# Retention: two key groups of packed heads instead of three, with zero-filled query halves

**Profiler page.** One profiled execution on the slowest core, in us unless ns is written; L12 is line 12 of the kernel. 1 busy time (PEld: TensorE's weight loads), 2 busy tenths in 40 slices (PEclk: granted clock), 3 DMA queues, 4 the chain that ended last, 5 costly groups with the idle time before them and its releaser, 6 DMA issues. The chain is left out here.

```text
span 3430.1 us, 38770 instructions
## 1 busy us (share of the span) xinstructions
PE 2487.2 (73%) x12628; PEld 1544.5 (45%) x12668; DVE 2347.0 (68%) x5882; ACT 1599.9 (47%) x2966; POOL 831.2 (24%) x414
## 2 busy tenths in 40 slices
PE   5967995788888886589951112688889778886457
PEld 4964663333434333389840111322222456675335
DVE  4454334499999998311268998688888699999531
ACT  3121112566666652111215774578878545554211
POOL 2000000567677774167500000000000011111022
PEclk9868997899999998689975555789999887787578
DMA  1121001202011110511200000144435400000221
GB/s 54 19 84 47 1 1 32 99 0 89 11 50 49 50 50 0 153 45 40 66 12 0 1 0 2 66 146 152 148 120 185 130 1 1 1 1 1 87 113 55
DMA packets 81797, 185.39 MB, mean 54 GB/s; under 512 B 35197, under 2 KB 52827, under 8 KB 76251
## 3 DMA queue, kind: packets, MB, share of 16 engines
q1 hardware_dynamic: 75452, 170.66, 14.7%
q0 software_dynamic: 6144, 12.25, 1.1%
HBM read 166.00 MB, written 24.77 MB: 56 GB/s over the span
## 5 line engine op out<-in xcount | busy, mean ns | idle before, releaser
L2078 POOL TENSOR_TENSOR mam_st<-mam_du,mam_b_rows 128x1536 f32<-128x1536 f32 x128 | 439.5, 3441 | 171.9 <-PE mam_ysum L2147 171.4
L2308 DVE TENSOR_TENSOR_SCAN mam_st<-mam_da,mam_st 128x512 f32<-128x512 f32 x384 | 441.1, 1204 | 35.9 <-ACT mam_da L2248 18.2
L2147 PE MATMUL mam_ysum<-mam_st,held_ident 128*128 128x512 f32 x768 | 387.0, 644 | 2.2 <-DVE mam_st L2314 2.2
L1714 ACT ACTIVATE cod_hp<-cod_up,cod_b 128x512 f32<-128x512 f32 x512 | 316.8, 704 | 81.8 <-PE cod_up L1575 81.8
L2248 ACT ACTIVATE mam_da<-mam_delta,mamw_decay 128x508 f32<-128x508 f32 x384 | 254.1, 683 | 184.6 <-DVE mam_st L2308 149.7
L2429 POOL TENSOR_TENSOR att_probs<-att_se,att_neg 128x1536 f32<-128x1536 f32 x16 | 55.1, 3444 | 927.1 <-DVE att_neg L2634 927.1
L2314 DVE TENSOR_TENSOR mam_st<-mam_st,mam_c_ps 128x1536 f32<-128x1536 f32 x128 | 224.4, 1753 | 17.1 <-PE mam_c_ps L2142 13.7
L2147 PEld LDWEIGHTS mam_ysum<-mam_st,held_ident 128*128 128x128 f32 x768 | 159.2, 207 | 169.4 <-issue 162.3
L558 DVE SCALAR_TENSOR_TENSOR held_h<-x_dn,held_gate,held_h 128x192 f32<-128x192 f32 x256 | 89.1, 411 | 182.7 <-PE x_dn L525 181.0
L2634 DVE MATCH_REPLACE8 att_neg<-att_top,att_neg 128x128 f32<-128x128 f32 x768 | 201.2, 275 | 0.2
L1856 DVE TENSOR_TENSOR cod_hp<-cod_hp,cod_gate 128x512 f32<-128x512 f32 x256 | 163.2, 679 | 46.0 <-ACT cod_hp L1714 45.5
(11 more groups left out here) (539 smaller groups left out, 5485.8 us busy)
## 6 DMA issues: line engine op xcount, KB each, us to landing
cod_wide_gates<-gate_scratch SPq DMA_DIRECT2D x128, 512.0 KB, 3.8
mam_b_rows<-b_scratch SPq DMA_DIRECT2D x32, 1024.0 KB, 7.3
slot_scratch<-in_slot_fresh SPq DMA_DIRECT2D x2, 3860.0 KB
sw_w<-in_L_w SPq DMA_DIRECT2D x1, 6144.0 KB
gr_w<-in_L_w SPq DMA_DIRECT2D x1, 5376.0 KB
gr_w<-in_L_w SPq DMA_DIRECT2D x1, 4608.0 KB
sw_w<-in_L_w SPq DMA_DIRECT2D x1, 4608.0 KB
gr_rows<-slot_scratch SPq DMA_DIRECT2D x40, 96.5 KB, 1.9
```

The source lines that it names most:

```text
L1714: nc.scalar.activation(hp[step % HOLD][:, j, :], up[u % BANKS][:], ACT.Gelu_apprx_tanh, bias=b1[:, sub * HT + f:sub * HT + f + 1]).then_in ...
L2078: nc.gpsimd.tensor_tensor(st[it % N_ST][:], du[r % 2][:], along(b_rows[:, p % RING, n % PIECE, :], 1, [P, MC, MT]), ALU.mult)\
L2147: last = nc.tensor.matmul(ysum[:, c, :], m.ident[:], st[it % N_ST][:, c, :], start=False, stop=(it % DS == DS - 1))
L2308: nc.vector.tensor_tensor_scan(fs, fa, fs, 0.0, ALU.mult, ALU.add).then_inc(scanned, 1)
```

**Old kernel.**

- time, median of 3: 3436.31 us
- span of the profiled execution: 3430.1 us
- PE busy: 2487.2 us (73%), 12628 instructions
- PEld busy: 1544.5 us (45%)
- DVE busy: 2347.0 us (68%)
- ACT busy: 1599.9 us (47%)
- POOL busy: 831.2 us (24%)
- retention stage, first projection to last addition: 51.9 to 223.5 us of the span
- mean DMA rate: 54 GB/s

**Task.**

```python
def _L0_attn_ref(x, Wq, bq, Wk, bk, Wv, bv):
    H = 12
    ...
    m, s, e = x.shape
    d = e // H
    def proj(W, b):
        y = jnp.einsum('mse,fe->msf', x, W) + b
        return y.reshape(m, s, H, d).transpose(0, 2, 1, 3)
    q = proj(Wq, bq)
    k = proj(Wk, bk)
    v = proj(Wv, bv)
    decay = _decay_mask(s, x.dtype)
    retention = jnp.einsum('mhsd,mhtd->mhst', q, k) * decay
    out = jnp.einsum('mhst,mhtd->mhsd', retention, v) + k
    mean = jnp.mean(out, axis=(2, 3), keepdims=True)
    var = jnp.var(out, axis=(2, 3), keepdims=True)
    out = (out - mean) / jnp.sqrt(var + EPS)
    return out.reshape(m, s, e)
```

**Patch.** Heads are packed two to a 32-row tile of the keys, so that 12 heads fit in two groups (the second holds its four heads twice). The queries stay in three groups; each head's queries stand in the half of the 32 rows in which its keys are, and the other half is zero. The scores multiply all 32 rows. The key projection, its bias and its weights shrink to two groups.

```diff
+KG = 2
+KEY_OF = (0, 0, 1)
...
-        k = s.sb("k", [P, HG, P])
+        k = s.sb("k", [P, KG, P])
...
-                for wqk, ps, kept, made in ((wq, q_ps, q_kept, q_made), (wk, k_ps, k_kept, k_made)):
+                for wqk, ps, kept, made, n in ((wq, q_ps, q_kept, q_made, HG), (wk, k_ps, k_kept, k_made, KG)):
                     pe.wait_ge(kept, b)
-                    for g in range(HG):
+                    for g in range(n):
...
-                        at = slice(32 * j, 32 * j + HD0)
-                        last = nc.tensor.matmul(sc[:, j, g * P:(g + 1) * P], k[at, g, :], q[at, g, :],
+                        at = slice(32 * j, 32 * j + 2 * HD0)
+                        last = nc.tensor.matmul(sc[:, j, g * P:(g + 1) * P], k[at, KEY_OF[g], :], q[at, g, :],
                                                 start=True, stop=True)
...
-                for dst, ps, bias, made, kept in ((q, q_ps, bq, q_made, q_kept), (k, k_ps, bk, k_made, k_kept)):
+                for dst, ps, bias, made, kept, n in ((q, q_ps, bq, q_made, q_kept, HG),
+                                                     (k, k_ps, bk, k_made, k_kept, KG)):
...
-                    for g in range(HG):
+                    for g in range(n):
...
-    def heads(w):
-        w = w.reshape(w.shape[:-1] + (HG, HJ, HD0))
-        return np.concatenate([w, np.zeros_like(w)], -1).reshape(w.shape[:-3] + (HG * P,))
+    def query_heads(w):
+        w = w.reshape(w.shape[:-1] + (H0, HD0))
+        out = np.zeros(w.shape[:-2] + (HG, HJ, 2, HD0), np.float32)
+        for h in range(H0):
+            g, j = divmod(h, HJ)
+            out[..., g, j, int(g == 1 or g == 2 and j >= 2), :] = w[..., h, :]
+        return out.reshape(w.shape[:-2] + (HG * P,))
+
+    def key_heads(w):
+        w = w.reshape(w.shape[:-1] + (H0, HD0))
+        out = np.zeros(w.shape[:-2] + (KG, HJ, 2, HD0), np.float32)
+        for j in range(HJ):
+            for half in range(2):
+                out[..., 0, j, half, :] = w[..., j + HJ * half, :]
+                out[..., 1, j, half, :] = w[..., 2 * HJ + j % 2 + 2 * half, :]
+        return out.reshape(w.shape[:-2] + (KG * P,))
...
-        w.wq, w.wk = s.sb("wq", [DC, 2, HG * P]), s.sb("wk", [DC, 2, HG * P])
+        w.wq, w.wk = s.sb("wq", [DC, 2, HG * P]), s.sb("wk", [DC, 2, KG * P])
...
-        w.bq, w.bk, w.bkv = s.sb("bq", [P, HG]), s.sb("bk", [P, HG]), s.sb("bkv", [P, 2 * D])
+        w.bq, w.bk, w.bkv = s.sb("bq", [P, HG]), s.sb("bk", [P, KG]), s.sb("bkv", [P, 2 * D])
```

More of the change, by code:

```diff
@@ L3208, in layout @@
          "types": rows(x["L0_tok_token_type_emb_table"])}
-    L["L0_wq"], L["L0_wk"] = turned(heads(x["L0_attn_Wq"].T)), turned(heads(x["L0_attn_Wk"].T))
+    L["L0_wq"], L["L0_wk"] = turned(query_heads(x["L0_attn_Wq"].T)), turned(key_heads(x["L0_attn_Wk"].T))
     L["L0_wkv"] = turned(np.concatenate([x["L0_attn_Wk"], x["L0_attn_Wv"]], 0).T)
-    L["L0_bq"] = heads(x["L0_attn_bq"]).reshape(HG, P).T
-    L["L0_bk"] = heads(x["L0_attn_bk"]).reshape(HG, P).T
+    L["L0_bq"] = query_heads(x["L0_attn_bq"]).reshape(HG, P).T
+    L["L0_bk"] = key_heads(x["L0_attn_bk"]).reshape(KG, P).T
     L["L0_bkv"] = rows(np.concatenate([x["L0_attn_bk"], x["L0_attn_bv"]]))
@@ L3238, in layout, with more_layout @@
     L["L1_sb2"] = x["L1_ffn_sb2"][None]
-    more_layout(x, L, np, rows, turned, heads, tiles)
+    more_layout(x, L, np, rows, turned, tiles)
     return {k: np.ascontiguousarray(v) for k, v in L.items()}
-def more_layout(x, L, np, rows, turned, heads, tiles):
+def more_layout(x, L, np, rows, turned, tiles):
     L["L3_router"], L["L3_rb"] = turned(x["L3_ffn_switch_w"]), rows(x["L3_ffn_switch_b"])
```

**Effect.** Run time stayed within half a per cent, down by 0.36%.

The kernel after took 3419.19 us (median of 20 runs, 3409.89 to 3429.2) against 3432.24 us for the kernel before on the same chips (20 runs, 3424.34 to 3438.37). The ratio is 0.9964, 95% interval 0.9956 to 0.9972: 12.4 us less, between 9.6 and 15.1.

The account below looks back on a forecast made before the run. The prediction took TensorE to bound the retention stage. From 3436.3 us it took 10.9 us (10.6 for the key projection, about 0.3 for the first batch's copy), giving 3425.5 us, range 3413 to 3436.

Parts of the forecast that it names:

- The place of the gain: Retention stage: TensorE sets the pace, busy 25.00 of 25.00 us, so what it loses in instructions the stage loses in time.
- The size of the removed group: Key projection, 12 matmul instructions a batch cut to 8: saves 0.45 or 0.85 us a batch, 10.6 us in all.
- What was kept: Retention stage: scores expected to cost the same 16.4 us over 14 batches; query projection and decay untouched, later stages only start earlier.
- a clock that recovers with less work: Granted clock of TensorE: could recover with less work and add a few us to the gain; no chance of its own.
- one that falls later: Granted clock falling at another place later could take the gain back; before times spread over 11 us; no chance of its own.
- The wider rows: Scores reading 32 rows instead of 16: same number and 128 columns, expected to cost what they did.
- a rival that doubled the scores: Fully used 32-row tiles stop overlapping; scores take twice 1.17 us a batch, adding 19 us, near 3444 us; slower given 0.06.
- ScalarE's copies: Copies of k shrink by one of three in 0.88 us, off the path except in the first batch, about 0.3 us.
- The sum: Whole kernel: 3436.3 less 10.9 us gives about 3425.5 us; faster by over 0.3% given 0.50, within 0.3% 0.44.

**Why the prediction was right in its sum, and where one term was off.**

**The main cause.** In the retention stage TensorE hardly ever waits (before the change it was busy for 152.34 of the 156.10 us from 51.9 to 208 us), and four of the twelve key projection matmul instructions of each batch were taken from it. In the whole program the change was worth 12.4 us (3432.24 to 3419.19 us, ratio 0.9964, interval 0.9956 to 0.9972). With these matmuls put back alone, some 7 us of it were lost again; about 4 us more came with the scores that read 32 rows: two kernels that have them and keep the twelve matmuls took 3426.11 and 3426.67 us against 3430.12, and their 24 runs together lie 3.8 us, give or take 2.1, below. In a program that runs the stage sixteen times, the projection alone cut to two groups, with the scores left at 16 rows (the heads in the upper halves left out), took 2722.9 us against 2839.3, 7.3 us a stage; the whole change took 2716.4 us, 7.7 us a stage. The two parts do not add up there: with the scores at 32 rows already, the smaller projection brought 2.5 us a stage (2757.2 to 2716.4 us).

**The place of the gain** (TensorE works back to back, so fewer instructions are less time): right. From 60 to 85 us of the kernel after it is busy 25.00 of 25.00 us, and with the third group's matmuls put back on TensorE alone, and nothing reading their result, the whole program went from 0.9964 of the time before to 0.9984 of it (interval 0.9974 to 0.9993).

**The size of the removed group** (0.45 us a batch at full clock, 0.85 at half, 10.6 us in all): right for the group itself. It shrank from 1.34 to 0.89 us and from 2.56 to 1.71 us, and over sixteen repeats it gave 11.9 us a stage.

**What was kept** (query projection, kv and scores as before): this is the step that failed. Its sum took the granted clock as given. In the profiles of the sixteen repeats the mean clock over the span fell from 0.769 to 0.756 (0.767 to 0.769 in the four runs of the one, 0.749 to 0.756 in those of the other), and the kv projection, whose instructions are the same, rose from 512 to 562 ns a matmul, the scores from 326 to 341 ns and the queries from 361 to 366 ns: 4.6 us a stage given back. The stage's term was therefore 7.7 us, not the 10.9 that the sum had. With a second key group taken away as well (the keys of four heads left out), the clock over the span fell to between 0.667 and 0.689 in four runs, which took 2788 to 2873 us, 4.5 to 9.8 us a stage more than with two groups; in the slowest of them the query projection rose to 420 ns. In the whole program the same step took 3418.17 us (ratio 0.9958, 0.994 to 0.9976), no gain on the change that can be seen. The prediction had named both a clock that recovers with less work and one that falls later, and had no term for either. It fell: with fewer projection matmuls in the loop, TensorE got the full clock for less of the time. What it is in the removed matmuls that had held the clock up is not shown.

The Trainium skill, "TensorE: Matmul & The Clock Gate", Part 1: The HAM clock gate, says that the throttled state is the default and that activity releases it. The order of the clocks here agrees (0.792, 0.756 and 0.667 to 0.689 with twelve, eight and four key matmul instructions a batch, all with 32-row scores). The same page of the Trainium skill, under "HAM oscillation — how this bites in real kernels", ties the lost clock to gaps in which TensorE idles. Here it was lost without them: from 104 to 125 us TensorE was busy 21.00 of 21.00 us at a granted clock of 0.66, and the measurement decides.

**The wider rows** (expected to cost nothing, with a rival that doubled the scores): the cost is nothing, 0.95 us a group of 24 matmul instructions at full clock with 16 and with 32 rows, and the rival is refuted; the whole program with three groups and 32-row scores took 0.999 of before (0.9978 to 1.0001). The Trainium skill, "TensorE: Matmul & The Clock Gate", "Step-by-step: what each phase is for", says that the row count does not matter to the time of a weight load, and the trace agrees: the scores' weight loads took 187 ns in the median with 16 and with 32 rows. What was not foreseen is that 32 rows gave 5.1 us a stage with three key groups (2839.3 to 2757.2 us over sixteen) and only 0.4 with two. The instructions were the same in number and columns; with three groups the clock over the span was 0.792 against 0.769. In the whole program about 4 us seem to come with the 32 rows. Why they matter is open: the rows may act on the clock themselves, or the loop may merely fall into another pattern of fast and slow stretches.

**ScalarE's copies** (off the path): right. With the third copy put back alone the program took 3416.06 us, ratio 0.9959 (0.9944 to 0.9974). The 0.3 us that the sum had for the first batch is too small to be seen there.

**The sum.** 10.9 us was forecast and 12.4 (9.6 to 15.1) measured. The forecast time, 3425.5 us, lies 6.3 us above the measured 3419.19, and 4.1 us of this are the start of the sum: 3436.31 us was the median of three runs, where twenty give 3432.24. Of the gain, only 7.7 us are shown to lie in the stage, and that in its repeated form. The rest, 1.9 to 7.4 us, lies behind it or in how the stage runs within the whole program. In single profiles, from the stage's last addition to the end of the span, the kernels with three key projections took 3207.2, 3212.0 and 3209.1 us and those with two or one 3201.9, 3204.6 and 3202.8 us, though no instruction of those stages was changed. In the profiled pair the later layers differ by 5.3 us: 5.1 us arise in one place, where the granted clock was 0.78 before and 0.94 after (24.12 and 19.03 us between the same two instructions), and the differences elsewhere nearly cancel. The same place is about as short in all the other profiles of the whole program, those with three key projections included (18.7 to 19.5 us), so it is not the key projection that makes it long. What makes the rest of the difference was not tried, and it stays open. The prediction's sum so came out partly by luck: its too large term for the stage covered a gain that it did not know of.

**What to carry to other kernels.**

Where TensorE is the limit and its granted clock moves between its two levels, price a removed matmul from its own measured time, and then ask what the clock does to the matmuls that stay: here 4.6 of the 11.9 us saved were given back through them, and a second, equal removal brought nothing in the whole program and cost 4.5 us a stage or more in the repeats. A TensorE that never idles is no proof of a full clock: read the granted clock of the stage before and after. When one profile holds a stage once and the clock scatters its length by several us, repeat the stage sixteen times in a cut-down program before splitting a gain among the parts of a change. Then check the split in the whole program too: with 32-row scores the smaller projection brought 2.5 us a stage in the repeats, but about 7 us in the whole program.

**What the runs showed of the hardware.**

- The clock halves under a TensorE without gaps, and it can do so within every batch. In the kernel after, from the timeline, the scores, queries and keys of a batch ran at half clock, where the same groups a few batches earlier took 0.95, 1.60 and 1.06 us. The clock rose during the kv projection, and the outputs ran at full clock:

```profile
107.95 1.66 PE L951 MATMUL ret_sc<-ret_q,ret_k 32*128 32x128 f32 x24
109.54 2.93 PE L935 MATMUL ret_q_ps<-held_xt,retw_wq 96*128 96x128 f32 x12
112.26 1.91 PE L935 MATMUL ret_k_ps<-held_xt,retw_wk 96*128 96x128 f32 x8
113.97 1.84 PE L940 MATMUL ret_kv_ps<-retw_wkv,held_xt 96*128 96x384 f32 x4
115.64 2.85 PE L964 MATMUL ret_o_ps<-ret_kv,ret_ret 128*128 128x16 f32 x24
118.43 1.66 PE L951 MATMUL ret_sc<-ret_q,ret_k 32*128 32x128 f32 x24
```

  The granted clock in two stretches of these rows:

```profile
107.95:113.90 5.95, 5.95 (x45) 5.73 (x45) 2.31 (x5) 0.89 (x3) 0.00 (x0) 0.50 0.34 74
115.70:118.10 2.40, 2.40 (x24) 2.40 (x22) 0.56 (x1) 0.00 (x0) 0.00 (x0) 1.00 0.00 0
```

- The outputs, 24 matmul instructions of 16 columns, feel the half clock too: 5.28 us at a granted clock of 0.50 (window 204.80 to 210.00 us of the kernel before) against 2.75 us at full clock, while the scores go from 0.95 to 1.66 us:

```profile
204.71 5.28 PE L962 MATMUL ret_o_ps<-ret_kv,ret_ret 128*128 128x16 f32 x24 [1.92 <-DVE ret_var L1065]
```

- The length of identical stages can fall on a few values and not spread evenly around a mean. In the sixteen-stage profiles, 9 of the 15 intervals with three groups and 16 rows were 173.6 to 174.2 us, those with 32 rows were all 167.0 to 167.4 or 170.1 to 170.8 us, and all but one of those with one group were 177.4 to 177.6 us. With two groups they spread more widely, from 160.3 to 174.4 us. An edit that removes no instruction, 32-row scores for 16-row ones, so moved a stage by 5.1 us.
